# The second bias of the last FFN, added in fp16 by GpSimd in VectorE's place

## The chip, the cores and the metric

One Trainium2 chip; all 8 NeuronCores run the same program, each on its own part of the data, and exchange nothing. The metric is device time in microseconds, of the slowest core. Of the engines, TensorE (PE) multiplies matrices, VectorE (DVE), ScalarE (ACT) and GpSimd (POOL) work on elements, and SyncE (SP) issues every DMA here.

## The reference

Input x has shape (32, 56, 56, 96): 32 frames of 56 x 56 positions with 96 channels. Two layers follow each other:

```
x = x + focal_modulation(layernorm(x))     # layer 0: depthwise convs in space and time, gates, projections
x = x + ffn0(layernorm(x))
x = x + depthwise_5x5_gate(layernorm(x))   # layer 1: (conv*alpha + bias) * x + x
x = x + ffn1(layernorm(x))
```

The FFN is a quantised two-layer perceptron over the 96 channels of a position. q8 rounds to fp8 with 5 exponent and 2 mantissa bits, q16 rounds to fp16:

```
h = relu(q16( q16(q8(t) @ q8(W1).T) + q8(b1) ))     # 384 hidden
y =      q16( q16(q8(h) @ q8(W2).T) + q8(b2) )      # 96
t = t + y                                           # fp32
```

The change concerns the outer rounding and the addition of q8(b2) in `y`, in ffn1 alone.

## The kernel before, in words

A core holds its frames in SBUF as `spat`, 112 partitions (two image rows of 56 positions) by 112 slabs of 96 channels, fp32: 28 row pairs (R) times 4 frames. The program runs in stages: a first norm with the projections of layer 0, its convolutions, then the modulation together with ffn0, then the convolution of layer 1, then ffn1, the last FFN, from about 542 us on. In the FFNs the work is cut into 29 units (UNITS): 27 row pairs with all 4 frames (112x384 elements) and two half units of 2 frames (112x192). Every engine has its own instruction stream, written out by hand: `turns(UNITS, lead, tail, turn)` counts k upward, and each call of `turn` lists, in order, which step of which unit the engine does next, as `f(relu, k - 3)` for the relu of unit k-3. An engine does its list strictly in order; semaphores say when a step's input is there.

In the last FFN a unit n passes through these steps:

- `bn_f` (VectorE, L297): mean and variance, two instructions of 112x192. `sd_f` (ScalarE, L306): square root. `rstd_f` (VectorE, L311): reciprocal.
- `norm_f` (VectorE, L1135): subtract the mean, multiply, round to fp8 into `f_x8`; four instructions of 112x96 (two scalars per partition each).
- `tr_f` (TensorE, L664): transpose through a matmul. `xT_f` (ScalarE, L883): copy to `f_xT`, fp8.
- `hid` (TensorE, L672): three matmuls, 384 hidden. `h16` (ScalarE, L891): round to fp16 out of PSUM.
- `relu` (VectorE, L1117): add b1 and relu in fp16, in place; three instructions of 128x448.
- `h8`: cast to fp8, 128x1344; units with even n on ScalarE (L899), with odd n on VectorE (L1126).
- `y` (TensorE, L681): twelve matmuls. `y16` (ScalarE, L905): round to fp16 into `f_y`, one of four buffers (DEPTH); it waits for the residual of unit n-4, which reads the buffer last.
- `yb` (VectorE, L1141): add q8(b2), fp16, in place in `f_y`; the bias is a 112x96 tile repeated over the frames. One instruction.
- `res` (GpSimd, L1291): add `f_y` to `spat`, fp32. One instruction. `store_out` (SP, L424): DMA of the unit to the output.

VectorE's turn in this stage is, in order: `rstd_f` (unit k+3), `relu` (k-3), `norm_f` (k+2), `yb` (k-6), `bn_f` (k+5), `h8` (k-3, odd units). ScalarE's: `sd_f` (k+4), `xT_f` (k), `y16` (k-5), `h16` (k-2), `h8` (k-3, even units). TensorE's: `hid` (k-1), `y` (k-4), `tr_f` (k+1). GpSimd has `res` (k-7) alone, and SP the stores of units 0 to 28 in order. ffn0 has the same `relu`, `yb` and `res`, on the same engines; there GpSimd also does the norm's centring (L315) and scaling (L319) and two steps for layer 1 (L1297, L319).

Of the kernel before, what the change touches and what calls it, by code (L numbers as in the profile page):

```python
# [18 lines left out]
ALU = mybir.AluOpType  # L19
# [7 lines left out]
C = 96  # L27
# [4 lines left out]
POS = 2 * W  # L32
# [33 lines left out]
DEPTH = 4  # L66


def metaformer(nc, x, strips, frame_taps, weights, ffn_weights_in, constants, out):
# [5 lines left out]
    def place(name, shape, dt):  # L75
        size = {F32: 4, F16: 2, FP8: 1}[dt]
        for d in shape[1:]:
            size *= d
        t = nc.alloc_sbuf_tensor_at(name, shape, dt, offset=cursor[0])
        cursor[0] += size + (-size) % 32  # L80
        return t
# [24 lines left out]
    b2q = [place(f"b2q{i}", [POS, C], F16) for i in range(2)]  # L106
# [60 lines left out]
    f_y = place("f_y", [POS, DEPTH, OWN, C], F16)  # L167
# [14 lines left out]
    with ExitStack() as ctx:  # L182
# [81 lines left out]
        sF = [Ffn("f0"), Ffn("f1")]  # L264
# [25 lines left out]
        def after_G(eng):  # L290
            eng.wait_ge(g_out, QUADS)
# [35 lines left out]
        frames = lambda n: OWN if n < R - 1 else OWN // 2  # L327
# [4 lines left out]
        def cut_edges(w, blocks):  # L332
            cols = w[:, :, W - 2:W - 2 + W * blocks].rearrange("p c (k n) -> p c k n", n=W)[:, :, :, 0:EDGE]
            return nc.gpsimd.tensor_tensor(cols, cols, edges[:].unsqueeze(1).unsqueeze(1).to_broadcast([POS, 4, blocks, EDGE]), ALU.mult)

        BANDS_FROM = 22
        T_PART = ((0, 4), (4, TT))

        def turns(count, lead, tail, turn):

            for k in range(-lead, count + tail):
                turn(k, lambda op, n, *h: op(n, *h) if 0 <= n < count else None)
# [5 lines left out]
        def layer(l, step):  # L348

            return lambda op, n, *h: step(lambda *a: op(l, *a), n, *h)  # L350
# [609 lines left out]
        def _(dve):  # L960
# [45 lines left out]
            def turn(k, a):  # L1006
                a(rstd_a, k + 2)
                if k == -2:
                    centre_weights()
                a(s_out, k - 1)  # L1010
                a(bn_a, k + 3)
                a(t_out, k - 1, 0)
                a(t_out, k - 1, 1)
                if k == 10:
                    ffn_biases()
            turns(R, 2, 1, turn)
            after_A(dve)
            dve.wait_ge(s_tmix_in, 16 * T)
# [61 lines left out]
            def turn(k, b):  # L1080
# [8 lines left out]
                b(out_t, k - 2)  # L1089
                b(out_s, k)  # L1090
            turns(PAIRS, 3, 2, turn)
            mean_rows()
            after_B(dve)
# [44 lines left out]

            def yb(l, n):
                dve.wait_ge(sF[l].y16, n + 1)  # L1140
                nc.vector.tensor_tensor(f_y[:, n % DEPTH, 0:frames(n)], f_y[:, n % DEPTH, 0:frames(n)], b2q[l][:].unsqueeze(1).to_broadcast([POS, frames(n), C]), ALU.add).then_inc(sF[l].yb, 1)  # L1141

            def q_mod(n):
                dve.wait_ge(c_ms, n + 1)
# [15 lines left out]
            def turn(k, u):  # L1160
                c, f = rows_only(u), layer(0, u)
                c(prod, k - 1)
                f(rstd_f, k - 2)
                u(rstd_d, k - 8)
                f(relu, k - 4)
                f(yb, k - 6)
                u(bn_d, k - 7)
                c(c_res, k - 1)
                f(bn_f, k - 1)
                f(h8, k - 4)  # L1170
                c(q_mod, k)
            turns(UNITS, 0, 9, turn)
            after_C(dve)

# [18 lines left out]
            def turn(k, c):  # L1193
                f = layer(1, c)
                f(rstd_f, k + 3)
                f(relu, k - 3)
                c(norm_f, k + 2)
                f(yb, k - 6)
                f(bn_f, k + 5)
                f(h8, k - 3)  # L1200
            turns(UNITS, 5, 6, turn)
# [2 lines left out]
        def _(pool):  # L1204
# [42 lines left out]
            def cut_w0(q):  # L1247
                pool.wait_ge(b_w0_in[q % BANDS], 16 * (q // BANDS + 1))
                cut_edges(b_w0[:, q % BANDS], 3).then_inc(b_w0_cut, 1)

            def cut_w1(q):
                pool.wait_ge(b_w1_in[q % BANDS], 16 * (q // BANDS + 1))
                cut_edges(b_w1[:, q % BANDS], 5).then_inc(b_w1_cut, 1)

            def turn(k, b):
                if k % 2 == 0 and k + 4 < PAIRS:
                    cut_w0(k // 2 + 2)
                    cut_w1(k // 2 + 2)
                b(prod_t1, k + 1)
                b(prod_t2, k)  # L1260
            cut_w0(0)
            cut_w1(0)
            turns(PAIRS, 3, 0, turn)
            for u in range(2):
                pool.wait_ge(a_q_stored[u], 16 * (R // 2))
# [23 lines left out]
            def res(l, n):  # L1289
                pool.wait_ge(sF[l].yb, n + 1)  # L1290
                nc.gpsimd.tensor_tensor(x_unit(n), x_unit(n), f_y[:, n % DEPTH, 0:frames(n)], ALU.add).then_inc(sF[l].out, 1)  # L1291
# [10 lines left out]
            def turn(k, u):  # L1302
# [3 lines left out]
                f(res, k - 6)  # L1306
                u(centre_f, k - 1)
            turns(UNITS, 0, 9, turn)
            after_C(pool)

            def cut_gw(i):
                if i < QUADS:
                    pool.wait_ge(g_w_in[i % G_BANDS], 16 * (i // G_BANDS + 1))
                    cut_edges(g_w[:, i % G_BANDS], 5).then_inc(g_w_cut, 1)
# [8 lines left out]
                cut_gw(i + 1)  # L1323
            after_G(pool)

            def turn(k, c):
                c(lambda n: res(1, n), k - 7)
            turns(UNITS, 0, 7, turn)


# [71 lines left out]
```

## Time and profile before

| | us |
|---|---|
| three runs of the kernel | 646.69, 652.66, 658.55 |
| their median | 652.66 |
| the profiled execution | 645.95 |
| its span, slowest core (core 2) | 644.2 |
| spans of all cores | 642.4 to 644.2 |

The span runs from the first to the last instruction of the slowest core; the rest of the execution's time, 1.75 us, lies around it. Busy shares over the whole span are TensorE 90%, VectorE 82%, ScalarE 72% and GpSimd 53%; they are averages over stages that differ. In the views, "busy" counts recorded instructions. Consecutive instructions of an engine overlap by some 0.08 us in the records, so that what one adds to a full engine is the distance from its start to the next start, and a merged row "x3" runs from the first start to the last end. "idle before <-X" is the time that the engine stood still and the instruction that ended it.

### The profile page before, as it was taken

The numbers are of one execution on the slowest core, as the hardware profiler recorded it, in microseconds if no ns is written. First come the engines' busy times: TensorE is split into PE (matmuls) and PEld (weight loads), VectorE is DVE, ScalarE is ACT, GpSimd is POOL, SyncE is SP. The second block draws the span as 40 slices with busy tenths as digits, with TensorE's granted clock in tenths as the row PEclk, the third lists the DMA queues.
The fourth block names the chain that finished last, engine by engine and source line by source line (L and its number), as shares of the span: only waits on it lengthen the run. The fifth ranks groups of instructions, "written<-read, shape, count | busy, mean of one in ns | idle before, by whom it ended". The sixth has DMA issues, their size and how long they took to land. (4 is left out here: it accounts for less than half of the span.)

```text
span 644.2 us, 14942 instructions; the slowest of 8 cores (642.4 to 644.2 us)
## 1 busy us (share of the span) xinstructions
PE 582.2 (90%) x5048; PEld 498.7 (77%) x5048; DVE 529.5 (82%) x1432; ACT 460.8 (72%) x906; POOL 344.5 (53%) x414
## 2 busy tenths in 40 slices
PE   4999999999999999999999999999769995677874
PEld 4999988888888888888878877777569995354543
DVE  4767776469999999999968999999855667999996
ACT  3665665688888888888548888888732222898896
POOL 5333343245555555555624788888886762022245
PEclk9999999999999999999999999999869998666575
DMA  8655638337756556443029422222007991021223
GB/s 221 180 155 171 189 90 213 107 94 183 183 161 165 129 163 164 129 133 95 1 75 232 112 66 74 70 75 67 12 1 188 248 248 38 2 52 46 57 52 98
DMA packets 37065, 76.32 MB, mean 118 GB/s; under 512 B 16474, under 2 KB 25114, under 8 KB 36798
## 3 DMA queue, kind: packets, MB, share of 16 engines
q1 hardware_dynamic: 36990, 75.36, 44.1%
q8 instruction: 42, 0.69, 0.5%
q14 instruction: 33, 0.27, 0.1%
HBM read 65.71 MB, written 15.23 MB: 126 GB/s over the span
## 5 line engine op out<-in xcount | busy, mean ns | idle before, releaser
L1291 POOL TENSOR_TENSOR spat<-spat,f_y 112x384 f32<-112x384 f32 (+1 forms) x58 | 54.7, 944 | 75.2 <-DVE f_y L1141 75.2
L1235 POOL TENSOR_TENSOR p1t<-g1t,tgate 64x392 f32<-64x392 f32 x48 | 48.7, 1015 | 76.5 <-DVE acct L1066 70.7
L681 PEld LDWEIGHTS ps<-w2q,f_h 128*128 128x128 fp8e5 x672 | 43.4, 117 | 51.5 <-issue 33.7
L319 POOL TENSOR_TENSOR a_x<-a_x,st_rstd 112x768 f32<-112x768 f32 x28 | 41.2, 1471 | 64.1 <-DVE st_rstd L311 63.9
L681 PE MATMUL ps<-w2q,f_h 128*128 128x96 fp8e5 x672 | 50.7, 241 | 22.5 <-ACT f_y L905 20.0
L607 PE MATMUL ps<-g1s,b_w 112*112 112x108 f32 (+1 forms) x576 | 64.4, 261 | 0.3 <-DVE spat L1055 0.3
L607 PEld LDWEIGHTS ps<-g1s,b_w 112*112 112x112 f32 x576 | 63.6, 178 | 0.6 <-issue 0.6
L891 ACT ACTIVATE f_h<-ps 128x1344 f16<-128x1344 f32 (+1 forms) x49 | 60.9, 1243 | 0.7
L607 PE MATMUL ps<-g_x,g_w 112*112 112x108 f32 (+1 forms) x576 | 57.6, 262 | 2.0 <-issue 1.3
L607 PEld LDWEIGHTS ps<-g_x,g_w 112*112 112x112 f32 x576 | 57.0, 178 | 2.6 <-issue 2.6
L672 PE MATMUL ps<-f_xT,w1q 96*128 96x448 fp8e5 (+1 forms) x174 | 55.1, 437 | 3.3 <-ACT f_h L891 2.6
L553 PEld LDWEIGHTS ps<-w_all,a_xB 97*128 97x128 f32 x392 | 48.1, 191 | 11.3 <-issue 11.3
L306 ACT ACTIVATE st_rstd<-stats,cols 112x4 f32<-112x4 f32 (+2 forms) x115 | 31.8, 296 | 30.1 <-DVE stats L297 29.9
L297 DVE BATCH_NORM_STATS2 stats<-spat 112x6 f32<-112x192 f32 x168 | 51.7, 347 | 1.7 <-POOL spat L1291 0.7
L1117 DVE TENSOR_SCALAR f_h<-f_h,b1q 128x448 f16<-128x448 f16 (+1 forms) x147 | 51.0, 400 | 0.6 <-ACT f_h L891 0.4
L1072 DVE TENSOR_TENSOR second<-acct,ps 64x196 f32<-64x196 f32 x96 | 49.4, 515 | 0.7
L943 ACT ACTIVATE ps<-ps,cols,gate_in 112x448 f32<-112x448 f32 x24 | 16.7, 698 | 45.9 <-PE ps L607 45.9
L1245 POOL TENSOR_TENSOR p2t<-g2t,tgate 64x392 f32<-64x392 f32 x48 | 48.7, 1015 | 0.0
L553 PE MATMUL ps<-w_all,a_xB 97*128 97x99 f32 x392 | 47.6, 273 | 0.0
L1024 DVE TENSOR_TENSOR b_wt<-tmix,consts 128x512 f32<-128x512 f32 x48 | 33.7, 703 | 15.1 <-PE ps L599 14.7
L824 ACT ACTIVATE b_tx<-second 128x392 f32<-128x392 f32 x48 | 44.5, 928 | 0.0
L319 POOL TENSOR_TENSOR f_x<-f_xn,st_rstd 112x384 fp8e5<-112x384 f32 (+1 forms) x29 | 33.6, 1158 | 17.8 <-DVE st_rstd L311 17.7
(122 smaller groups left out, 1634.3 us busy)
## 6 DMA issues: line engine op xcount, KB each, us to landing
b_w<-strip_copies SPq DMA_DIRECT2D x24, 593.2 KB, 6.2
g_w<-strip_copies SPq DMA_DIRECT2D x24, 593.2 KB, 6.8
b_w<-strip_copies SPq DMA_DIRECT2D x24, 397.2 KB, 6.3
a_x<-in_x SPq DMA_DIRECT2D x28, 336.0 KB, 3.5
q_scratch<-a_q SPq DMA_DIRECT2D x28, 168.0 KB, 2.9
c_q<-q_scratch SPq DMA_DIRECT2D x28, 168.0 KB, 2.4
c_x<-in_x SPq DMA_DIRECT2D x28, 168.0 KB, 2.3
y<-spat SPq DMA_DIRECT2D x27, 168.0 KB, 2.7
```

What stands on the lines that cost most here:

```text
L297: op = nc.vector.bn_stats(stats[:, s.slot + n % s.depth, i, :], src[:, 2 * i:2 * i + 2, :].rearrange("p t c -> p c t"))
L319: nc.gpsimd.tensor_tensor(dst, src, wide(st_rstd[:, s.slot + n % s.depth, 0:count], count), ALU.mult, **cast).then_inc(s.normed, 1)
L553: mm = nc.tensor.matmul(ps[:, A_T[h], CG * (b - lo):CG * (b - lo) + CG], a_xB[:, n % 2, TP * b:TP * b + TP], wft[:, :], start=True, stop=True)
L607: mm = nc.tensor.matmul(o[:, lo:hi], w[:, POS * (1 - off):POS * (2 - off)], rhs[:, lo + off * OWN:hi + off * OWN], start=(i == 0), stop=(i ...
L672: mm = nc.tensor.matmul(ps[:, f_bank(l, n) + m, 0:POS * frames(n)], w1q[l][:, 128 * m:128 * m + 128], f_xT[:, n % DEPTH, 0:POS * frames(n) ...
L681: mm = nc.tensor.matmul(ps[:, F_Y, C * j:C * j + C], f_h8[:, n % 2, HALF * m + POS * j:HALF * m + POS * j + 128], w2q[l][:, m, :], start=( ...
L891: nc.scalar.activation(h16_slot(l, n), ps[:, f_bank(l, n):f_bank(l, n) + HB, 0:POS * frames(n)], ACT.Copy).then_inc(sF[l].h16, 1)
L1072: op = nc.vector.tensor_tensor(temp[0:OWNP, :, 2 * p + g], acct[0:OWNP, p % 2, g], ps[OWNP * g:OWNP * g + OWNP, B_TM[p % 3], 0:NT], ALU.add)
L1117: op = nc.vector.tensor_scalar(h16_slot(l, n)[:, m, :], h16_slot(l, n)[:, m, :], b1q[l][:, m:m + 1], 0.0, ALU.add, ALU.max)
L1235: nc.gpsimd.tensor_tensor(p1t[0:OWNP, p % 2], g1t[0:OWNP, p % 2], both(tgate[0:OWNP, 0]), ALU.mult).then_inc(b_p1t, 1)
L1245: nc.gpsimd.tensor_tensor(p2t[0:OWNP, p % 2], g2t[0:OWNP, p % 2], both(tgate[0:OWNP, 1]), ALU.mult).then_inc(b_p2t, 1)
L1291: nc.gpsimd.tensor_tensor(x_unit(n), x_unit(n), f_y[:, n % DEPTH, 0:frames(n)], ALU.add).then_inc(sF[l].out, 1)
```

## The change

The addition is put into a helper that takes the engine. VectorE's turn in the last FFN loses `yb`; GpSimd's turn gains `yb_pool` of unit k-6, in front of `res` of unit k-7. ffn0 keeps the addition on VectorE. The operation, its operands and its types are the same.

```diff
+        def add_b2(engine, l, n):
+
+            return engine.tensor_tensor(f_y[:, n % DEPTH, 0:frames(n)], f_y[:, n % DEPTH, 0:frames(n)], b2q[l][:].unsqueeze(1).to_broadcast([POS, frames(n), C]), ALU.add)
+
...
             def yb(l, n):
                 dve.wait_ge(sF[l].y16, n + 1)
-                nc.vector.tensor_tensor(f_y[:, n % DEPTH, 0:frames(n)], f_y[:, n % DEPTH, 0:frames(n)], b2q[l][:].unsqueeze(1).to_broadcast([POS, frames(n), C]), ALU.add).then_inc(sF[l].yb, 1)
+                add_b2(nc.vector, l, n).then_inc(sF[l].yb, 1)
...
                 f(relu, k - 3)
                 c(norm_f, k + 2)
-                f(yb, k - 6)
                 f(bn_f, k + 5)
                 f(h8, k - 3)
...
+            def yb_pool(n):
+                pool.wait_ge(sF[1].y16, n + 1)
+                add_b2(nc.gpsimd, 1, n).then_inc(sF[1].yb, 1)
+
             def turn(k, c):
+                c(yb_pool, k - 6)
                 c(lambda n: res(1, n), k - 7)
             turns(UNITS, 0, 7, turn)
```

## Rows read from the trace of the kernel before

**Rows 1.** The page's 40 slices of the span, busy share in tenths: VectorE and GpSimd.
```profile
DVE  4767776469999999999968999999855667999996
POOL 5333343245555555555624788888886762022245
```

**Rows 2.** Chain of waits from 530 to 645 us: its shares by line.
```profile
by line: DVE f_x L1135 19.0%; DVE f_h L1117 10.9%; DVE stats L297 10.3%; PE ps L607 9.3%; issue 8.9%; DVE f_h L1126 8.8%; DVE f_h_third L1117 5.5%; DVE f_y L1141 5.1%; PE ps L681 3.2%; ACT f_h L891 3.1%; ACT f_y L905 2.7%; DVE st_rstd L311 
```

**Rows 3.** Busy us (x instructions) by stretch: start:end, length, PE, PEld, DVE, ACT, POOL.
```profile
570.85:609.94 39.09, 30.04 (x229) 18.73 (x228) 39.09 (x139) 34.64 (x54) 10.60 (x13) 0.54 0.22 54
```

**Rows 4.** Groups of ScalarE, same stretch: busy us, mean ns, idle before and its releaser.
```profile
L306 ACT ACTIVATE st_rstd<-stats,cols 112x4 f32<-112x4 f32 x12 | 3.6, 299 | 4.4 <-DVE stats L297 4.4
```

**Rows 5.** VectorE in order of time, 583 to 590 us: start us, us recorded, line, operation.
```profile
583.88 1.22 DVE L1126 CAST f_h<-f_h 128x1344 fp8e5<-128x1344 f16 x1
585.02 0.16 DVE L311 RECIPROCAL st_rstd<-st_rstd 112x4 f32<-112x4 f32 x1
585.11 0.79 DVE L1117 TENSOR_SCALAR f_h<-f_h,b1q 128x448 f16<-128x448 f16 x3
585.82 1.04 DVE L1135 TENSOR_SCALAR f_x<-spat,stats,st_rstd 112x96 fp8e5<-112x96 f32 x4
586.78 0.35 DVE L1141 TENSOR_TENSOR f_y<-f_y,b2q 112x384 f16<-112x384 f16 x1
587.05 0.61 DVE L297 BATCH_NORM_STATS2 stats<-spat 112x6 f32<-112x192 f32 x2
...
587.66 1.05 DVE L1117 TENSOR_SCALAR f_h_third<-f_h_third,b1q 128x448 f16<-128x448 f16 x3
588.64 1.04 DVE L1135 TENSOR_SCALAR f_x<-spat,stats,st_rstd 112x96 fp8e5<-112x96 f32 x4
```

**Rows 6.** GpSimd in order of time, six instructions between 438 and 641 us.
```profile
438.70 1.56 POOL L319 TENSOR_TENSOR f_x<-f_xn,st_rstd 112x384 fp8e5<-112x384 f32 x1 [0.82 <-DVE st_rstd L311]
...
442.18 0.83 POOL L315 TENSOR_TENSOR f_xn<-spat,stats 112x384 f32<-112x384 f32 x1
...
587.21 0.89 POOL L1291 TENSOR_TENSOR spat<-spat,f_y 112x384 f32<-112x384 f32 x1 [2.82 <-DVE f_y L1141]
...
625.40 1.40 POOL L1291 TENSOR_TENSOR spat<-spat,f_y 112x384 f32<-112x384 f32 x1 [1.45 <-DVE f_y L1141]
...
637.39 1.93 POOL L1291 TENSOR_TENSOR spat<-spat,f_y 112x384 f32<-112x384 f32 x2 [0.79 <-DVE f_y L1141]
...
640.24 0.53 POOL L1291 TENSOR_TENSOR spat<-spat,f_y 112x192 f32<-112x192 f32 x1 [0.19 <-DVE f_y L1141]
```

**Rows 7.** VectorE in order of time: a cast before GpSimd's first instruction of the stage.
```profile
558.67 0.84 DVE L1126 CAST f_h<-f_h 128x1344 fp8e5<-128x1344 f16 x1
```

**Rows 8.** VectorE in order of time, 617 us and 624 to 627 us.
```profile
617.04 1.36 DVE L1117 TENSOR_SCALAR f_h_third<-f_h_third,b1q 128x448 f16<-128x448 f16 x3
...
624.50 0.55 DVE L1135 TENSOR_SCALAR f_x<-spat,stats,st_rstd 112x96 fp8e5<-112x96 f32 x2
...
625.25 0.81 DVE L1117 TENSOR_SCALAR f_h_third<-f_h_third,b1q 128x448 f16<-128x448 f16 x3
625.99 1.12 DVE L1135 TENSOR_SCALAR f_x<-spat,stats,st_rstd 112x96 fp8e5<-112x96 f32 x2
```

**Rows 9.** VectorE in order of time, 438 to 440 us (first FFN).
```profile
438.52 0.79 DVE L1117 TENSOR_SCALAR f_h<-f_h,b1q 128x448 f16<-128x448 f16 x3
439.23 0.35 DVE L1141 TENSOR_TENSOR f_y<-f_y,b2q 112x384 f16<-112x384 f16 x1
```

**Rows 10.** The page's costliest groups: mean ns of a GpSimd product.
```profile
L1235 POOL TENSOR_TENSOR p1t<-g1t,tgate 64x392 f32<-64x392 f32 x48 | 48.7, 1015 | 76.5 <-DVE acct L1066 70.7
```

**Rows 11.** ScalarE in order of time, 583 to 590 us: the fp16 copies.
```profile
584.62 0.47 ACT L905 ACTIVATE f_y<-ps 112x384 f16<-112x384 f32 x1
...
588.33 0.47 ACT L905 ACTIVATE f_y<-ps 112x384 f16<-112x384 f32 x1
```

**Rows 12.** VectorE in order of time: its last add.
```profile
639.67 0.48 DVE L1141 TENSOR_TENSOR f_y<-f_y,b2q 112x192 f16<-112x192 f16 x1 [0.24 <-ACT f_y L905]
```

## The prediction

> **What bounds the kernel now.** I read the slices first: in the last 100 us VectorE is full while GpSimd does little [rows 1]. That invites the change; the question is whether VectorE's fullness is work or waiting. The chain of waits over the last 115 us comes next: five of its six largest steps are VectorE's in the last FFN, and the add that the change moves (L1141) has only 5.1% of it [rows 2]. Then the busy time by stretch: from 570.85 to 609.94 us VectorE is busy for all 39.09 us, ScalarE for 34.64, GpSimd for 10.60 [rows 3]. ScalarE's square root, one to a unit, runs twelve times in it, so a unit takes 3.26 us and two units 6.515; ScalarE needs 2.89 a unit and idles 4.4 us in all in front of that square root, until VectorE's statistics come [rows 4]. So VectorE sets the pace and ScalarE follows it.
>
> Last the timeline of VectorE over two units [rows 5]. Taken from one start to the next: reciprocal 0.09, three relus 0.71, four normalisations 0.96, the fp16 add 0.27, statistics with the next reciprocal 0.61. Every second unit a cast follows. The pattern repeats six times in the stretch, and two of its entries are too long: the relus after the second reciprocal take 0.98, and the cast 1.14 (583.88 to 585.02). GpSimd's residual runs beside both: 587.21 to 588.10 over the first of those relus [rows 6]. Without GpSimd beside it the cast is recorded at 0.84 [rows 7] where it is 1.22 here, or 0.76 to the next start. So VectorE loses 0.27 + 0.38 = 0.65 us in two units because GpSimd is running. Check: 0.76 + 2 x (0.71 + 0.96 + 0.61) = 5.32; two adds 0.54; the loss 0.65; sum 6.51 against 6.515 measured.
>
> **What opposition costs.** Three relus take 1.36 us beside GpSimd, 0.79 without [rows 8, 9]: 0.57 more. Two normalisations, fp32 in and fp8 out, take 1.12 with GpSimd's residual beside them and 0.55 just before it: again 0.57. The residual itself, 0.89 when unopposed, takes 1.40 there, so it waited for the relus, and then the normalisation waited for it: it ended 0.74 us after the last relu [rows 6, 8]. The statistics show no such loss [rows 5]. So relu, cast and normalisation cannot run beside a GpSimd add; statistics and reciprocal can. Per two units that is 0.76 + 1.42 + 1.92 = 4.10 us of VectorE which opposes GpSimd, and 1.22 which does not.
>
> The Trainium skill ("SBUF — State Buffer", section "Who interferes with whom") says the two engines share one port pair, held for a whole instruction, and that the later one fully blocks. The trace agrees that the later one stops, but shows a price of 0.57, less than the 0.89 of the residual. With 0.89 for each the sum would be the third rival's.
>
> **The change, part by part.** *Removed from VectorE:* one add per unit, 0.27 us on its path, 29 times; its wait for the fp16 copy goes with it and never showed in the steady part, where VectorE has no idle time [rows 3].
>
> *Added to GpSimd:* one add of 112x384 per unit, both inputs and the output fp16. No such row exists. GpSimd's other two-input instructions of that size or close to it take 0.83 (442.18, fp32, statistics broadcast), 0.89 (587.21, the residual, one input fp16) [rows 6] and 1.02 (392 elements, one input repeated) [rows 10]; the half-sized residual at 640.24 takes 0.53 [rows 6] and bounds it below, as if fp16 halved the work. I take 0.88, the row that already reads this fp16 tile. Each 0.1 us more or less moves the opposition as much: 0.53 would give 21 x 0.35 = 7.4 us back, 1.02 would add 2.9. GpSimd's own time becomes 1.77 of 3.26 a unit: room enough.
>
> *Moved:* the add now starts as soon as ScalarE's copy ends, and the residual of the unit before follows at once, since its add was done a turn earlier. GpSimd works in bursts of 1.77 us. Where do they fall? The copies end at 585.09 and 588.80 [rows 11]: 1.1 to 1.2 us after VectorE's statistics end, as ScalarE's order (square root, transposed copy, this copy) hangs on them; that phase stays. After a cast it is the start of the relus; the whole burst meets relus and normalisations: 2 x 0.57 = 1.14. In the other unit it is the middle of the normalisations: the add costs 0.57, and the residual then meets the fourth normalisation (0.57) or runs over the statistics into the cast (0.16: its 0.74 or so of holding less 0.58). I take the middle, 0.37, so 0.94.
>
> New pair: 5.32 + 1.14 + 0.94 = 7.40 instead of 6.515, or 0.44 more a unit. With units 0 to 20 before the normalisations run out, that is 21 x 0.44 = 9.3 us. ScalarE (2.89) and TensorE stay under the new 3.70.
>
> *Waits and queues.* On GpSimd, residual n now stands behind add n+1 and its wait for copy n+1, a unit later. Behind it wait store n on SP's queue and copy n+4, which needs the buffer; four buffers leave it about two units, so nothing is late in the middle. At the end it is: from 637.39, when copy 26 is there, GpSimd has adds 26 to 28 and residuals 25 to 28 left, in the order 0.88, 0.88, 0.53, 0.88, 0.53, 0.53, 0.53: 4.76 us, to 642.15. Before, its last residual ended at 640.77 [rows 6], as VectorE's short adds ran between them [rows 12]. That is +1.4. In the eight units of the tail each relu string is opposed once more, 0.57 less the 0.27 saved, about 2 us, half of it beside ScalarE's work: +1.0, bounded by 0 and 2.4.
>
> Sum: 9.3 + 1.4 + 1.0 = 11.7. The profiled execution took 645.95 us (span 644.2 and 1.7 around it): 657.7, so 658. The three runs shown had 646.69, 652.66 and 658.55; the median is 1.0% above the profiled one, which I keep in the range and not in the sum.
>
> **Rivals.**
> *GpSimd waits its turn.* At 438.70 GpSimd's instruction took 1.56 instead of 0.83 while VectorE ran three relus and an add at full speed [rows 6, 9]. If VectorE's strings always pass, in a unit after a cast the add still stops the first normalisation (as at 625.99) and the residual waits for the statistics: 0.57. In the other both wait: the cast loses 0.2, the residual gets in behind it and stops the next relu, 0.6. The pair is 5.32 + 1.37 = 6.69, +0.09 a unit, +1.8, and +2.4 at the end: 650. For it: that row. Against it: relu to normalisation did yield to GpSimd, and normalisations leave more air between them (0.24 us for 96 elements) than relus of 448.
> *The work finds cover, faster.* The two adds together replace 0.54 + 0.65 = 1.19 us of a pair; if the four GpSimd instructions oppose less than that, 0.30 us each, the kernel gains. The place is the 0.61 us of statistics and reciprocal, or a fp16 add that holds less. At today's opposition of 0.65 the pair is 5.97, -0.27 a unit, -5.7, +1.4 at the end: 641.6. Below 2 x 2.89 = 5.78 ScalarE would hold it: 639. Against it: the copy's phase puts the burst on relus and normalisations.
> *Every instruction blocks in full.* 0.88 lost for each: 5.32 + 3.52 = 8.84, +1.16 a unit, +24.4, +2.4: 673. This is what the page's rule gives. Against it: the fully opposed rows lost 0.57.
>
> **How the numbers follow.** Forecast (654 to 664) 0.54; waiting (648 to 653) 0.25; cover (638 to 645) 0.13; full blocking (667 to 674) 0.08. Two per cent, about what a measurement of this kernel can tell from no change, is 658.9 and 633.0 on the profiled scale. The forecast lies 1.8% up; a bit over four tenths of it (0.24) is above the bound, and so is full blocking (0.08), with 0.02 for a bad meeting of both in the tail: slower 0.34. Cover reaches 633 only with a short add: 0.03. Within: 0.63. The range that leaves out two tenths goes from 646 (part of the cover case) to 669; the forecast's own is 654 to 664.
>
> **What would show it.** Right: VectorE still full from 570 to 620 with no L1141 on it; relus or normalisations of 0.8 to 0.9 us, some four in a pair; pairs of 7.2 to 7.7; GpSimd's adds near 0.88 in twos, some stretched to 1.4; the last residual over 1 us later after the last copy. Wrong: pairs under 6.6, normalisations at 0.32 throughout (waiting or cover), an add under 0.6, or ScalarE without idle time before its square root.

## The result, and the profile after

The changed kernel is slower: 664.37 us (median of four runs, 662.68 to 679.42) against 649.67 (646.11 to 658.55) of the kernel before in the same comparison. The ratio is 1.0253, with a 95% interval of 1.0218 to 1.0288, taken without runs in which the cores of one die fell behind the others. That is about 16 us. The profiled execution took 665.04 us, span 663.2.

Where the time lies is seen from the normalisations, the first and last work of the stage's steady part. The first row below is of the kernel before, the second of the changed one (instructions of one line: nanoseconds min/median/max, first and last start in us):

```profile
L1135 DVE TENSOR_SCALAR f_x<-spat,stats,st_rstd x112: 299/319/880, 546.0 to 626.8; 112x96 fp8e5<-112x96 f32 x112
```

```profile
L1139 DVE TENSOR_SCALAR f_x<-spat,stats,st_rstd x112: 299/325/1018, 549.0 to 642.6; 112x96 fp8e5<-112x96 f32 x112
```

From the first normalisation to the last it was 80.8 us and is 93.6: +12.8. From there to the end of the span it was 17.4 and is 20.6: +3.2. The sum, 16.0, agrees with the ratio. The slowest core of the profiled run also entered the stage 3.0 us later (549.0), but that is not the change's: its other cores entered between 544.2 and 547.7, those of the kernel before between 544.4 and 546.9, and two faster kernels below entered at 548.9 and ended by 642.4. The stretch from first to last normalisation took 80.7 to 80.8 us on each of the eight cores and takes 93.4 to 93.6.

Busy time over six pairs of units, columns as in [rows 3], and two groups of the same stretch, as in [rows 4]:

```profile
568.93:615.85 46.92, 30.95 (x228) 19.43 (x228) 46.92 (x127) 34.61 (x54) 22.34 (x24) 0.50 0.18 45
```

```profile
L306 ACT ACTIVATE st_rstd<-stats,cols 112x4 f32<-112x4 f32 x12 | 3.6, 299 | 12.3 <-DVE stats L297 12.3
L1139 DVE TENSOR_SCALAR f_x<-spat,stats,st_rstd 112x96 fp8e5<-112x96 f32 x48 | 27.4, 631 | 0.0
```

Twelve units take 46.92 us, a pair 7.82; it was 6.515 [rows 3]. VectorE is still busy in every microsecond although it lost twelve adds. ScalarE does the same work and now idles 12.3 us in front of its square root, where it was 4.4 [rows 4]. The normalisations have a mean of 631 ns; unopposed they take 0.32. So part of VectorE's busy time is waiting, which the records count as busy. TensorE's granted clock, the figure behind GpSimd's, is 0.50 in this stretch (its lower level, 1.2 GHz) and was 0.54; but TensorE is busy for 30.95 of the 46.92 us, and VectorE never stands idle to wait for it.

VectorE over one pair, in order of time (as [rows 5]):

```profile
592.39 0.84 DVE L1130 CAST f_h<-f_h 128x1344 fp8e5<-128x1344 f16 x1
593.15 0.17 DVE L311 RECIPROCAL st_rstd<-st_rstd 112x4 f32<-112x4 f32 x1
593.24 0.79 DVE L1121 TENSOR_SCALAR f_h<-f_h,b1q 128x448 f16<-128x448 f16 x3
593.95 2.23 DVE L1139 TENSOR_SCALAR f_x<-spat,stats,st_rstd 112x96 fp8e5<-112x96 f32 x4
596.10 0.61 DVE L297 BATCH_NORM_STATS2 stats<-spat 112x6 f32<-112x192 f32 x2
596.63 0.15 DVE L311 RECIPROCAL st_rstd<-st_rstd 112x4 f32<-112x4 f32 x1
596.71 0.79 DVE L1121 TENSOR_SCALAR f_h_third<-f_h_third,b1q 128x448 f16<-128x448 f16 x3
597.42 2.33 DVE L1139 TENSOR_SCALAR f_x<-spat,stats,st_rstd 112x96 fp8e5<-112x96 f32 x4
599.68 0.61 DVE L297 BATCH_NORM_STATS2 stats<-spat 112x6 f32<-112x192 f32 x2
```

GpSimd in the same time:

```profile
593.68 1.11 POOL L338 TENSOR_TENSOR f_y<-f_y,b2q 112x384 f16<-112x384 f16 x1 [1.81 <-ACT f_y L909]
594.76 0.88 POOL L1294 TENSOR_TENSOR spat<-spat,f_y 112x384 f32<-112x384 f32 x1
597.92 0.92 POOL L338 TENSOR_TENSOR f_y<-f_y,b2q 112x384 f16<-112x384 f16 x1 [2.29 <-ACT f_y L909]
598.81 0.88 POOL L1294 TENSOR_TENSOR spat<-spat,f_y 112x384 f32<-112x384 f32 x1
```

The cast and both relu strings run at their unopposed length. Everything is lost in the two strings of normalisations: 2.23 and 2.33 us instead of 1.04, that is 1.19 and 1.29, or 2.48 a pair in four stops of 0.62. With VectorE's own 5.32 this makes 7.80, the pair. GpSimd's add waits at 593.68 for the relus to end (1.11 us) and takes 0.92 otherwise; the residual follows it at once.

The end, GpSimd (as [rows 6]), ScalarE's last copy, and, third, that copy in the kernel before:

```profile
656.14 0.98 POOL L338 TENSOR_TENSOR f_y<-f_y,b2q 112x384 f16<-112x384 f16 x1
657.09 0.88 POOL L1294 TENSOR_TENSOR spat<-spat,f_y 112x384 f32<-112x384 f32 x1
657.93 0.54 POOL L338 TENSOR_TENSOR f_y<-f_y,b2q 112x192 f16<-112x192 f16 x1
658.43 0.88 POOL L1294 TENSOR_TENSOR spat<-spat,f_y 112x384 f32<-112x384 f32 x1
659.27 0.54 POOL L338 TENSOR_TENSOR f_y<-f_y,b2q 112x192 f16<-112x192 f16 x1
659.77 1.01 POOL L1294 TENSOR_TENSOR spat<-spat,f_y 112x192 f32<-112x192 f32 x2
```

```profile
658.19 0.33 ACT L909 ACTIVATE f_y<-ps 112x192 f16<-112x192 f32 x1 [0.82 <-PE ps L685]
```

```profile
639.31 0.33 ACT L905 ACTIVATE f_y<-ps 112x192 f16<-112x192 f32 x1 [0.82 <-PE ps L681]
```

GpSimd works without a pause from 656.14 to 660.78, 2.26 us past the last copy (658.52). Before, its last residual ended at 640.77 [rows 6], 1.13 us past the last copy, which ended at 639.64.

### The profile page after: what moved, and what is told of

It is laid out like the page before. It is cut to its first block and busy times, and to the rows that moved or that the text cites. A ratio compares the mean times of both kernels' runs of the same rounds, so it can differ in the third digit from the quotient of the medians.

```text
span 663.2 us, 14942 instructions; the slowest of 8 cores (658.3 to 663.2 us)
## 1 busy us (share of the span) xinstructions
PE 586.0 (88%) x5048; PEld 500.8 (76%) x5048; DVE 540.5 (81%) x1403; ACT 461.0 (70%) x906; POOL 364.4 (55%) x443
## 5 line engine op out<-in xcount | busy, mean ns | idle before, releaser
L338 POOL TENSOR_TENSOR f_y<-f_y,b2q 112x384 f16<-112x384 f16 (+1 forms) x29 | 28.4, 980 | 67.8 <-ACT f_y L909 67.7
L611 PE MATMUL ps<-g_x,g_w 112*112 112x108 f32 (+1 forms) x576 | 59.1, 263 | 2.6 <-issue 2.3
L1139 DVE TENSOR_SCALAR f_x<-spat,stats,st_rstd 112x96 fp8e5<-112x96 f32 x112 | 53.4, 537 | 0.0
L1294 POOL TENSOR_TENSOR spat<-spat,f_y 112x384 f32<-112x384 f32 (+1 forms) x58 | 50.6, 872 | 0.3 <-DVE f_y L338 0.3
L1028 DVE TENSOR_TENSOR b_wt<-tmix,consts 128x512 f32<-128x512 f32 x48 | 33.5, 699 | 16.0 <-PE ps L603 15.9
```

The lines of the kernel that those rows point to most:

```text
L611: mm = nc.tensor.matmul(o[:, lo:hi], w[:, POS * (1 - off):POS * (2 - off)], rhs[:, lo + off * OWN:hi + off * OWN], start=(i == 0), stop=(i ...
L1139: op = nc.vector.tensor_scalar(f_x8[:, n % DEPTH, C * j:C * j + C], x_unit(n)[:, j, :], moment(i, 1, frames(n))[:, j:j + 1], st_rstd[:, i, ...
```

## The experiments

The theory is opposition: an instruction of GpSimd stops VectorE's relus, casts and normalisations, and these stop it. The rival is a longer chain: copy, add and residual now follow each other on a slow engine, and buffers and stores come later. Times of each experiment are compared with the kernel before, on the same chip.

**An add that nobody waits for.** VectorE keeps its bias add, and GpSimd gets one more, on a tile of its own (set to zero before the stage).

```diff
+            def idle_add(n):
+                pool.wait_ge(sF[1].y16, n + 1)
+                pool.wait_ge(idle_set, n + 1)
+                nc.gpsimd.tensor_tensor(idle16[:, 0:frames(n)], idle16[:, 0:frames(n)], b2q[1][:].unsqueeze(1).to_broadcast([POS, frames(n), C]), ALU.add).then_inc(idle_set, 1)
+
             def turn(k, c):
+                c(idle_add, k - 6)
                 c(lambda n: res(1, n), k - 7)
```

> The kernel before (VectorE keeps its bias add), and on GpSimd one more fp16 add of 112x384 per unit on a tile of its own, started by ScalarE's copy as in the changed kernel; nothing of the computation waits for it. Opposition: the pair of units grows from 6.5 by two stops of 0.6 to 0.7 us to some 7.8 us, the time by 12 to 15 us to about 660. Longer chain (the time comes from copy, add, residual and store following each other on GpSimd): nobody waits for this add, so about 647 as before.

Measured: ratio 1.0281 (1.0221 to 1.0342). VectorE, in order of time:

```profile
591.25 1.70 DVE L1137 TENSOR_SCALAR f_x<-spat,stats,st_rstd 112x96 fp8e5<-112x96 f32 x4
592.87 0.35 DVE L1143 TENSOR_TENSOR f_y<-f_y,b2q 112x384 f16<-112x384 f16 x1
593.14 0.61 DVE L299 BATCH_NORM_STATS2 stats<-spat 112x6 f32<-112x192 f32 x2
593.67 1.22 DVE L1128 CAST f_h<-f_h 128x1344 fp8e5<-128x1344 f16 x1
...
594.90 1.45 DVE L1119 TENSOR_SCALAR f_h<-f_h,b1q 128x448 f16<-128x448 f16 x3
```

GpSimd beside it:

```profile
591.49 0.91 POOL L1334 TENSOR_TENSOR idle<-idle,b2q 112x384 f16<-112x384 f16 x1 [0.79 <-ACT f_y L907]
593.29 0.88 POOL L1293 TENSOR_TENSOR spat<-spat,f_y 112x384 f32<-112x384 f32 x1 [0.89 <-DVE f_y L1143]
594.96 1.01 POOL L1334 TENSOR_TENSOR idle<-idle,b2q 112x384 f16<-112x384 f16 x1 [0.79 <-ACT f_y L907]
```

The idle add at 591.49 stretches a string of normalisations from 1.04 to 1.70, the one at 594.96 a string of relus from 0.79 to 1.45: 0.66 each. The residual still costs the cast its 0.38 (1.22 for 0.84). The pair is 6.515 + 2 x 0.66 = 7.83, and that is what the casts' distance shows. No result hangs on the add, and the residual behind it waits for VectorE's add, as before (0.89 us at 593.29), so the chain is no longer than it was; a longer chain is out as the main cause. The time is up by some 18 us, more than the 12 to 15 expected: 13.7 of them lie between the first and the last normalisation (94.5 us instead of 80.8), and the rest was not taken apart.

**The add left out.** Neither engine adds the second bias, which is missing in the output; the residual follows the copy.

```diff
-            def yb_pool(n):
+            def res_only(n):
                 pool.wait_ge(sF[1].y16, n + 1)
-                add_b2(nc.gpsimd, 1, n).then_inc(sF[1].yb, 1)
+                nc.gpsimd.tensor_tensor(x_unit(n), x_unit(n), f_y[:, n % DEPTH, 0:frames(n)], ALU.add).then_inc(sF[1].out, 1)
...
-                c(yb_pool, k - 6)
-                c(lambda n: res(1, n), k - 7)
+                c(res_only, k - 6)
```

> The changed kernel with the second bias of the last FFN left out altogether: GpSimd does the residual right after ScalarE's copy, VectorE has no add. Opposition: each unit loses one stop of 0.6 to 0.7 us, which falls on relus or normalisations and no longer on the statistics; pair 5.32 + 1.2 to 1.4 = 6.5 to 6.7, so about 646 to 649 although VectorE has 0.27 us less to do per unit. Longer chain: one step fewer than either kernel, pair near ScalarE's 5.8 to 6.0, so 639 to 641.

Measured: ratio 1.0010 (0.9996 to 1.0023), pair 6.57. VectorE, the normalisations of two units:

```profile
592.76 1.71 DVE L1139 TENSOR_SCALAR f_x<-spat,stats,st_rstd 112x96 fp8e5<-112x96 f32 x4
...
596.48 1.61 DVE L1139 TENSOR_SCALAR f_x<-spat,stats,st_rstd 112x96 fp8e5<-112x96 f32 x4
```

VectorE does 0.54 us less a pair than before, and not a microsecond of it arrives: the residual alone, started by the copy, stops the normalisations by 0.67 and 0.57, where it cost 0.65 a pair behind VectorE's add. So of the changed kernel's four stops a pair two are the residual's, in its new place, and use up what VectorE saves; the two of the add are the loss.

**Two channels of 96.** GpSimd's add and residual keep place, order and waits but handle two channels only; bias and residual of the others are left out.

```diff
-                add_b2(nc.gpsimd, 1, n).then_inc(sF[1].yb, 1)
+                tiny = f_y[:, n % DEPTH, 0:frames(n), 0:2]
+                nc.gpsimd.tensor_tensor(tiny, tiny, b2q[1][:, 0:2].unsqueeze(1).to_broadcast([POS, frames(n), 2]), ALU.add).then_inc(sF[1].yb, 1)
+
+            def tiny_res(n):
+                pool.wait_ge(sF[1].yb, n + 1)
+                x = x_unit(n)[:, :, 0:2]
+                nc.gpsimd.tensor_tensor(x, x, f_y[:, n % DEPTH, 0:frames(n), 0:2], ALU.add).then_inc(sF[1].out, 1)
...
                 c(yb_pool, k - 6)
-                c(lambda n: res(1, n), k - 7)
+                c(tiny_res, k - 7)
```

> The changed kernel with GpSimd's add and its residual done on 2 of 96 channels only; bias and residual of the other channels are left out. The order, the waits and the count of instructions stay. Opposition: with holds of under 0.1 us VectorE's pair falls towards its own 5.32, and ScalarE's 5.8 becomes the bound: pair 5.8 to 6.0, time 637 to 641. Longer chain: the same two steps and waits follow each other, only shorter by 0.75 us each: above 650.

Measured: 640.98 us, ratio 0.9890 (0.9870 to 0.9911); pairs of 5.3 to 5.8. Busy time of 30 us, and ScalarE's square root in them:

```profile
575.00:605.00 30.00, 21.70 (x208) 13.88 (x208) 28.98 (x113) 29.38 (x47) 8.26 (x22) 0.77 0.26 64
```

```profile
L306 ACT ACTIVATE st_rstd<-stats,cols 112x4 f32<-112x4 f32 x10 | 3.3, 331 | 0.0
```

Now ScalarE is the full one (29.38 of 30.00) and no longer idles in front of its square root. This is what taking the add off VectorE could bring at most if GpSimd held nothing up: about 7 us. It includes the residual's own stops, 0.65 a pair in the kernel before, which are gone here too, and a shorter last residual.

**The burst behind the normalisations.** The add also waits for the turn's normalisations.

```diff
                 pool.wait_ge(sF[1].y16, n + 1)
+                pool.wait_ge(nF[1].normed, min(n + 8, UNITS))
                 add_b2(nc.gpsimd, 1, n).then_inc(sF[1].yb, 1)
```

> The changed kernel, but GpSimd's add also waits until VectorE has done the turn's normalisations, so that the burst of add and residual begins where the statistics begin. Opposition, with the place of the burst deciding: the add runs over statistics and reciprocal (0.61 us) and loses about 0.3, the residual stops one relu (0.6) in each unit: pair about 7.0 instead of 7.8, so 654 to 657. Rival, a fixed price for each GpSimd instruction wherever it falls: 663 as the changed kernel. Longer chain: everything on GpSimd starts 0.7 us or more later, 663 or above.

Measured: profiled execution 660.31 us, ratio 1.0264 (1.0161 to 1.0367), an interval too wide to set it apart from the changed kernel. The trace does: the pair is 7.36. VectorE:

```profile
589.31 1.32 DVE L1130 CAST f_h<-f_h 128x1344 fp8e5<-128x1344 f16 x1
...
590.64 1.36 DVE L1121 TENSOR_SCALAR f_h<-f_h,b1q 128x448 f16<-128x448 f16 x3
591.92 1.04 DVE L1139 TENSOR_SCALAR f_x<-spat,stats,st_rstd 112x96 fp8e5<-112x96 f32 x4
...
593.49 1.77 DVE L1121 TENSOR_SCALAR f_h_third<-f_h_third,b1q 128x448 f16<-128x448 f16 x3
```

The direction is as opposition by place has it, and a fixed price per instruction is out; the size was missed (7.0 expected). The normalisations are free (1.04), but cast and relus pay 0.48, 0.57 and 0.98, 2.03 in all: the add starts 0.15 us after the last normalisation has ended and takes 0.91, so it outlasts statistics and reciprocal by more than I gave it. GpSimd's add ahead of the cast shown:

```profile
589.01 0.91 POOL L338 TENSOR_TENSOR f_y<-f_y,b2q 112x384 f16<-112x384 f16 x1 [1.49 <-DVE f_x L1139]
```

**The residual behind its own add.**

```diff
                 c(yb_pool, k - 6)
-                c(lambda n: res(1, n), k - 7)
+                c(lambda n: res(1, n), k - 6)
```

> The changed kernel with the residual of a unit right behind its own add, no longer behind the add of the unit after. Opposition: two instructions per burst as before, so the pair stays at 7.8; only the end changes, where the last copy is followed by one add and one residual of a half unit, 0.5 to 0.8 us less: 661.5 to 663. Longer chain (the residual held up by one unit costs buffers and stores): 3 us or more less, 660 or below.

Measured: ratio 1.0286 (1.0237 to 1.0336); slower than expected by both theories. The pair is 7.90 to 7.91, the first one 8.07. GpSimd:

```profile
591.11 0.92 POOL L338 TENSOR_TENSOR f_y<-f_y,b2q 112x384 f16<-112x384 f16 x1 [2.05 <-ACT f_y L909]
592.11 0.88 POOL L1294 TENSOR_TENSOR spat<-spat,f_y 112x384 f32<-112x384 f32 x1
594.80 1.11 POOL L338 TENSOR_TENSOR f_y<-f_y,b2q 112x384 f16<-112x384 f16 x1 [1.81 <-ACT f_y L909]
595.99 0.97 POOL L1294 TENSOR_TENSOR spat<-spat,f_y 112x384 f32<-112x384 f32 x1
```

The residual starts 0.08 us after the add's end instead of 0.03 ahead of it, since it waits for that add to land. In the second burst VectorE slips a normalisation in between the two and is stopped at the one after. The chain was shortened by a unit, and nothing was gained by it.

**A GpSimd instruction that reads nothing.**

```diff
+            def idle_set(n):
+                pool.wait_ge(sF[1].y16, n + 1)
...
+                nc.gpsimd.memset(second[0:POS, 896 * (n % 2):896 * (n % 2) + 896], 0.0).then_inc(idle_done, 1)
+
             def turn(k, c):
+                c(idle_set, k - 6)
                 c(lambda n: res(1, n), k - 7)
```

> The kernel before, and on GpSimd one memset of 112x896 fp32 per unit on memory of its own, started by ScalarE's copy; nothing of the computation waits for it. It is as long as the add (0.84 us) and reads nothing. If any instruction of GpSimd stops VectorE's relus, casts and normalisations: as the idle add, pair 7.8, about 662. If only what GpSimd reads stops them: pair 6.5 as before, about 647.

Measured: ratio 1.0231 (1.0155 to 1.0307), pair 7.58 to 7.63. VectorE, and GpSimd's memsets beside it:

```profile
590.73 1.44 DVE L1136 TENSOR_SCALAR f_x<-spat,stats,st_rstd 112x96 fp8e5<-112x96 f32 x4
...
594.13 1.49 DVE L1118 TENSOR_SCALAR f_h<-f_h,b1q 128x448 f16<-128x448 f16 x3
```

```profile
590.95 0.88 POOL L1331 MEMSET second<- 112x896 f32 x1 [0.76 <-ACT f_y L906]
...
594.17 0.84 POOL L1331 MEMSET second<- 112x896 f32 x1 [0.76 <-ACT f_y L906]
```

A memset stops normalisations (1.44 for 1.04) and relus (1.49 for 0.79) too. It isn't only what GpSimd reads. The stop of the normalisations is smaller than the add's, 0.40 us for 0.66, and with it the pair stays below the 7.8 expected; why is open.

**Three versions of the kernel before that use this.** First, the cast ahead of the bias add, so that no cast follows the statistics:

```diff
                 c(norm_f, k + 2)
+                f(h8, k - 3)
                 f(yb, k - 6)
                 f(bn_f, k + 5)
-                f(h8, k - 3)
```

> The kernel before with VectorE's cast ahead of its bias add, so that the statistics and the reciprocal always follow the add together and the cast no longer meets GpSimd's residual. Opposition: the loss on the cast (0.38 a pair) goes and that on the relu (0.27) stands twice: pair 6.4 instead of 6.5, 1 to 1.5 us less, about 646 against 647.5. If the place of the residual did not matter: no change; if the later statistics hold up ScalarE: some us more.

Measured: pair 6.39, as expected; ratio 0.9988 (0.9957 to 1.0019), which in time can't be told from no change. Second, the residual requested as the statistics begin:

```diff
                 f(relu, k - 3)
+                f(yb, k - 6)
                 c(norm_f, k + 2)
-                f(yb, k - 6)
...
+                    if j == frames(n) - 2:
+                        op.then_inc(f_near, 1)
                 op.then_inc(nF[1].normed, 1)
...
+            def late_res(n):
+                pool.wait_ge(f_near, min(n + 9, UNITS))
+                res(1, n)
+
             def turn(k, c):
-                c(lambda n: res(1, n), k - 7)
+                c(late_res, k - 7)
```

> The kernel before with VectorE's bias add moved ahead of the normalisations and GpSimd's residual started by the last normalisation but one, so that it is requested when the statistics begin and no longer 0.15 us after. Opposition: the residual ends 0.15 to 0.2 us earlier against VectorE's list, the losses of 0.38 and 0.27 a pair shrink by that much: pair 6.15 to 6.2, some 3 to 3.8 us less, about 644. If the residual gets in ahead of the last normalisation it stops that by 0.6 and the pair grows to 7.0, 652.

Measured: 644.55 us, ratio 0.9952 (0.9920 to 0.9983), pair 6.08. It beats both kernels, the one before by half a per cent. VectorE, and GpSimd's residual of the first of the two units:

```profile
590.98 0.61 DVE L298 BATCH_NORM_STATS2 stats<-spat 112x6 f32<-112x192 f32 x2
591.51 1.00 DVE L1127 CAST f_h<-f_h_third 128x1344 fp8e5<-128x1344 f16 x1
...
595.07 0.84 DVE L1118 TENSOR_SCALAR f_h<-f_h,b1q 128x448 f16<-128x448 f16 x3
```

```profile
590.90 0.90 POOL L1294 TENSOR_TENSOR spat<-spat,f_y 112x384 f32<-112x384 f32 x1 [1.69 <-DVE f_x L1136]
```

The residual now starts 0.08 us ahead of the statistics, where it started 0.16 behind them [rows 5, 6]; the cast loses 0.16 instead of 0.38, the relus 0.05 instead of 0.27. Third, both at once, with the cast directly behind the bias add (shown against the second version):

```diff
                 f(yb, k - 6)
+                f(h8, k - 3)
                 c(norm_f, k + 2)
                 f(bn_f, k + 5)
-                f(h8, k - 3)
```

> The kernel before with the bias add and the cast both ahead of the normalisations and the residual started by the last normalisation but one: nothing that GpSimd stops follows the statistics and the reciprocal closely. Opposition: the earlier residual alone has pair 6.085 with 0.16 lost on the cast and 0.05 on one relu; here 0.05 on each relu is left, pair 5.96, 1 to 1.5 us less than with the residual alone, about 643. If ScalarE's 5.8 with its waits sets the end: no more than 0.5 us gained on that kernel. If the cast ahead holds up the next relu's chain through TensorE: slower than it.

Measured: pair 5.96, as expected; ratio 0.9924 (0.9890 to 0.9957), also faster than both kernels. Its interval overlaps that of the second version, and in both profiles the first normalisation starts at 548.9 us and the last at 626.1: the shorter pair gains nothing there, and whether the cast's place adds anything in time stays open.

## Why the prediction was right or wrong

*What bounds the stage* held: VectorE is full before and after, ScalarE follows its statistics, and freed of opposition ScalarE takes over (the two-channel run).

*Opposition as the mechanism* held, by the idle add above all: an add without any consumer costs as much as the changed kernel loses. The signs named in advance are there: a full VectorE without the add on it, GpSimd's instructions in twos, four stops a pair. The sizes are above those given: a pair of 7.82 where I named 7.2 to 7.7, stops of 0.62 where I took 0.57.

*The size of four stops* was the term that missed most. I took 1.14 for a unit after a cast and measured 1.19. For the other unit I took 0.94, with the residual half over the statistics; it is 1.29. The residual never reaches the statistics: the add stops the third normalisation, VectorE gets the fourth one requested, and the residual stops that at the full price (0.92 us instead of 0.32). So the upper end of the bound (0.57) was right for this step, and the middle wrong. The pair loses 2.48 instead of 2.08, and 21 units give 13.5 us instead of 9.3 (12.8 measured over a stretch whose first and last pairs are shorter).

*The fp16 add's duration*, taken as 0.88, is 0.92 where its start isn't held up: a small part of the same miss.

*The phase of the burst* held as a time: the copy ends 1.21 us after the statistics give way to the cast (592.39 to 593.60), as before (583.88 to 585.09) [rows 5, 11]. ScalarE's copy in the pair above:

```profile
593.13 0.47 ACT L909 ACTIVATE f_y<-ps 112x384 f16<-112x384 f32 x1
```

What the burst meets in the unit after a cast was wrong: I had it start with the relus and stop them, but the add waits for the relus, and both stops fall on the first two normalisations (0.91 and 0.92 us, 0.32 without). That 1.14 comes so near the 1.19 measured is partly luck: a stop costs about the same at either place.

*The end* was 1.1 us later instead of 1.4, from GpSimd's unbroken string after the last copies. *The tail's relus* were mis-sized as well: I took 1.0 with a bound of 2.4, but from the last normalisation to ScalarE's last copy it is 15.9 us instead of 12.8, 3.1 more. One string of relus in it takes 2.74 us instead of 0.79, beside GpSimd instructions without a pause between them, and it lies on the chain of work that ended last:

```profile
649.80 2.74 DVE L1121 TENSOR_SCALAR f_h_third<-f_h_third,b1q 128x448 f16<-128x448 f16 x3 [0.77 <-ACT f_h_third L895]
```

No run splits the rest of the 3.1. The tail as a whole shows only 3.2, because the profiled core of the kernel before took 3.4 us from its last residual to the end of the span, and that of the changed kernel 2.4.

*The forecast as a number*: 658 on the profiled scale, 11.7 us up; measured 16. The range of 646 to 669 holds the median; the forecast's own, 654 to 664, ends just below it, and the two per cent that I called the less likely side were passed. The direction and the cause were right, the sum was short by about a quarter: by 3.5 us in the steady part and by 0.8 in the tail.

*The rivals.* GpSimd waiting its turn is half true: at the relus it does (1.11 us for the add at 593.68), and then it gets in among the normalisations, where I doubted that it would wait. Cover did not come: the residual alone, without the add, already eats what VectorE saves. Full blocking at 0.88 for each would be a pair of 8.84; the stops by add and residual are 0.57 to 0.69. Here the Trainium skill ("SBUF — State Buffer", section "Who interferes with whom") says that a GpSimd instruction and a VectorE one in a two-port mode exclude each other for a whole instruction. The trace agrees about the exclusion, for the memset too, which has no input; the price that it shows is lower than the whole instruction by some 0.3 us, as if part of the waiting instruction ran on meanwhile; no run here takes that apart.

## What to carry to other kernels

A full engine may be full of waiting: subtract the unopposed length of each instruction from the recorded one before you decide to relieve it. Moving an elementwise step from VectorE to GpSimd removes its time there, but adds a stop wherever it then meets relus, casts or scalings, here 0.6 us for 0.27 saved; count where each of GpSimd's instructions will fall, the moved one's followers too. It can pay more to move GpSimd's existing work by a quarter of a microsecond (0.24 here), under instructions that don't oppose it, than to give it more.

## What the runs showed of the hardware

GpSimd's add of 8 elements per partition stays small only if it can start: in the two-channel run the add had a mean of 594 ns and the residual behind it 209. The adds that met VectorE's cast took 0.89 to 1.04 us (one started at 584.20, beside a cast from 584.19 to 585.03, and ended at 585.09), the others in that stretch 0.20 to 0.33.

```profile
L1332 POOL TENSOR_TENSOR f_y<-f_y,b2q 112x8 f16<-112x8 f16 x11 | 6.5, 594 | 21.7 <-ACT f_y L909 21.7
L1337 POOL TENSOR_TENSOR spat<-spat,f_y 112x8 f32<-112x8 f32 x11 | 2.3, 209 | 0.0
```

Whether GpSimd gets into a string of relus depends on when it asks: its idle add at 594.96 came 0.06 us after the start of a relu string (594.90) and stopped it in the middle, while the changed kernel's add at 593.68 came 0.44 after one (593.24) and had to wait for its end. In the pair shown of the changed kernel, a string of normalisations let it in twice, one after the other, in either unit. And where GpSimd's residual ran beside the two statistics, in the kernel before (587.05) and in the second version (590.98), they kept the 0.61 us that they take without it (596.10 in the changed kernel).
